# Factorization-machine layer: blocks loaded, summed and split in the place of their low parts, and a reordered first pass

## What was changed

- The buffers `raw`, `xs` and `xs_raw` go. A block of beta or W is loaded into the place in `t_lo` where the low part of an operand will stand, its sums T are made there too, and the low part is written over its own source (`t_lo_in`, a float32 view of the same memory). The same for x in `s_lo` (`s_lo_in`).
- Both halves k of an operand are cast, subtracted and squared by one instruction (1024 elements a partition in place of twice 512). The operands for pass c + 1 take 7 steps in place of 8; in pass 0 they lie in groups 3 to 7 (1, 1, 2, 2 and 1 steps).
- Pass 0 starts with pieces: half of x's blocks of pair 0, B11 in two halves, then the rest. The x of pairs 2 and 3 is loaded at once, that of pairs 4 to 7 as slots come free; GpSimd makes the sums S two pairs ahead.
- Groups 0 and 1 are interleaved: TensorE makes each of the 7 products for both pairs before the next product. Two of the first sums T (T1 and T3) move from GpSimd to VectorE.
- Q has a buffer of its own (`q_in`), filled in the last pass. There are 10 warm-up matmuls in place of 9.

```diff
+SPLIT_FIRST = [B11, B21, T1, T3, B22, T2, T4]
+SPLIT_LATER = [T3, B11, T1, B22, T2, B21, T4]
...
+def steps_in(c, i):
+    if c == 0:
+        return {3: [1], 4: [2], 5: [3, 4], 6: [5, 6], 7: [7]}.get(i, [])
+    return [i] if i else []
...
+        def x_at(p):
+            if p < 2:
+                return s_hi_in[:, HALF - 1 - p, :, :]
+            return s_lo_in[:, p % HALF if p < PAIRS else slot_of(p - PAIRS)[1], :, :]
...
+        def t_at(c, op):
+            if c == 0:
+                return ub[:, :, :] if op == T1 else t_hi_in[:, 1, op, :, :]
+            if c == Q_PASS and op in (B11, B21, B22):
+                return q_in[:, op, :, :]
+            return t_lo_in[:, c % 2, op, :, :]
...
-            load_x(0)
-            load_raw(0)
-            load_raw(1)
-            sp.wait_ge(s_lo_ready, 2)
-            load_x(1)
+            load_x_part(0, 0, x_front_loaded)
+            load_first(B11, 0, b11_loaded[0])
+            load_first(B11, 1, b11_loaded[1])
+            load_x_part(1, 0, x_front_loaded)
+            load_first(B21, None, b21_loaded)
+            load_x_part(0, 1, x_rest_loaded)
+            load_first(B12, None, b12_loaded)
+            load_x_part(1, 1, x_rest_loaded)
+            load_first(B22, None, b22_loaded)
+            load_x(2)
+            load_x(3)
+            load_blocks(1)
             store_s(0)
+            store_s(1)
...
+            for g in range(2):
+                pe.wait_ge(s_hi_ready, s_split_place(g, False))
+                pe.wait_ge(s_lo_ready, s_split_place(g, False))
+                whole(g, g, BANK_A, A11, B11, True, True).then_inc(p1_made, 1)
+            for g in range(2):
+                pe.wait_ge(r1_copied, g + 1)
+                whole(g, g, BANK_A, A12, B21, False, True).then_inc(p2_made, 1)
...
-                nc.vector.tensor_tensor(t_lo[:, slot, t_op, n % 2, :], place,
-                                        as_f32(t_hi[:, slot, t_op, n % 2, :]), ALU.subtract
+            def split_low(c, op, ks=slice(0, KP)):
+                dve.wait_ge(t_hi_ready, t_split_place(c, op, ks.stop - 1))
+                nc.vector.tensor_tensor(t_lo[:, c % 2, op, ks, :], t_at(c, op)[:, ks, :],
+                                        as_f32(t_hi[:, c % 2, op, ks, :]), ALU.subtract
                                         ).then_inc(t_lo_ready, 1)
...
+            split_s(0, 0, front)
+            split_low(0, B11, slice(0, 1))
+            split_low(0, B11, slice(1, 2))
+            split_s(1, 1, front)
+            split_low(0, B21)
+            dve.wait_ge(b12_loaded, 16)
+            sum_first(T1, t_hi_in[:, 1, B12, :, :], t_at(0, B11))
+            split_low(0, T1)
+            split_s(0, 0, rest)
+            dve.wait_ge(b22_loaded, 16)
+            sum_first(T3, t_at(0, B22), t_hi_in[:, 1, B12, :, :])
+            split_s(1, 1, rest)
+            split_low(0, T3)
+            split_low(0, B22)
+            split_low(0, T2)
+            split_low(0, T4)
+            add_r2(0)
+            add_c12(0)
+            split_s(2, 2)
+            add_c21(0)
...
+            sum_s(0)
+            sum_s(1)
+            pool.wait_ge(first_t_summed, 1)
+            pool.wait_ge(b22_loaded, 16)
+            sum_t(0, T2)
+            pool.wait_ge(b21_loaded, 16)
+            sum_t(0, T4)
+            sum_s(2)
```

More of the change, by code:

```diff
@@ L16 @@
 OPS = 7
[L17 to L31, removed]
+WARM_UP = 10
+A11, A12, A22, S4, S1, S2, S3 = range(OPS)
+A21 = S4
+T1, B22, B11, B21, T2, T3, T4 = range(OPS)
+B12 = T1
+SQUARED = [B12, B11, B22, B21]
+W_PASS, Q_PASS = PASSES, PASSES + 1
+SPLIT_FIRST = [B11, B21, T1, T3, B22, T2, T4]
+SPLIT_LATER = [T3, B11, T1, B22, T2, B21, T4]
+SPLIT_Q = [B11, T1, T3, T2, B21, B22, T4]
+SUM_ORDER = [T3, T1, T2, T4]
+SUM_ORDER_Q = [T1, T2, T3, T4]
 def pairs_of(number):
@@ L41, with squares_in, t_split_place, t_sum_place @@
 LINEAR_PAIRS = [3, 2, 0, 1, 4, 5, 6, 7]
-SPLIT_FIRST = [B11, T3, T1, T2, B21, B22, T4]
-SPLIT_LATER = [B11, T3, B21, T1, B22, T2, T4]
-SPLIT_Q = [B11, T1, T3, T2, B21, B22, T4]
+def steps_in(c, i):
+    if c == 0:
+        return {3: [1], 4: [2], 5: [3, 4], 6: [5, 6], 7: [7]}.get(i, [])
+    return [i] if i else []
+def squares_in(i):
+    return {1: [0], 2: [1, 2], 3: [3]}.get(i, [])
+def t_split_place(c, op, k=KP - 1):
+    if c == 0:
+        return 1 + k if op == B11 else SPLIT_FIRST.index(op) + 2
+    if c == Q_PASS:
+        return 8 + OPS * (c - 1) + SPLIT_Q.index(op) + 1
+    return 8 + OPS * (c - 1) + SPLIT_LATER.index(op) + 1
+def t_sum_place(c, op):
+    if c == 0:
+        return {T2: 1, T4: 2}[op]
+    return 2 + 4 * (c - 1) + (SUM_ORDER_Q if c == Q_PASS else SUM_ORDER).index(op) + 1
+def s_split_place(p, rest=True):
+    if p < 2:
+        return p + (3 if rest else 1)
+    return p + 3
+def group_before(g):
+    return {1: 0, 2: 1}.get(g, g)
+def slot_of(l):
+    return (3, 0) if l % 2 == 0 else (2, 1)
 def fm_layer(nc, x_p, beta_p, w_p, bias, out):
@@ L97, in fm_layer @@
         bias_all = ub[:, :, :].rearrange("p a c -> p (a c)")
-        warm_up = r7[:, 0:256].bitcast(bf16)
+        warm_up = r7_main[:, 0:256].bitcast(bf16)
         warm_up_ready = sem("warm_up_ready")
[L101 to L104, removed]
+        x_front_loaded = [sem(f"x_front_loaded{i}") for i in range(2)]
+        x_rest_loaded = [sem(f"x_rest_loaded{i}") for i in range(2)]
@@ L105, in fm_layer @@
+        x_loaded = [sem(f"x_loaded{i}") for i in range(HALF)]
+        b11_loaded = [sem(f"b11_loaded{i}") for i in range(KP)]
+        b21_loaded = sem("b21_loaded")
+        b12_loaded = sem("b12_loaded")
+        b22_loaded = sem("b22_loaded")
+        right_loaded = sem("right_loaded")
+        left_loaded = sem("left_loaded")
+        q_loaded = sem("q_loaded")
         s_stored = [sem(f"s_stored{i}") for i in range(HALF)]
@@ L207, in f_at, with load_first, load_blocks @@
                 return sq[:, :, :, :].rearrange("p r c h -> p r (c h)")
[L208 to L224, removed]
+            return q_in[:, 0:2, :, :].rearrange("p r c h -> p r (c h)")
         @block.sync
         def _(sp):
[L228 to L242, removed]
+            def load_first(op, k, loaded):
+                ks = slice(0, KP) if k is None else slice(k, k + 1)
+                sp.dma_start(t_hi_in[:, 1, op, ks, :], beta_p[0][:, op, ks, :]).then_inc(loaded, 16)
+            def load_blocks(c):
+                source = w_p if c == W_PASS else beta_p[c]
+                sp.dma_start(t_lo_in[:, c % 2, 0:2, :, :], source[:, 0:2, :, :]).then_inc(right_loaded, 16)
+                sp.dma_start(t_lo_in[:, c % 2, 2:4, :, :], source[:, 2:4, :, :]).then_inc(left_loaded, 16)
             def store_s(p):
-                sp.wait_ge(s_hi_ready, p + 2)
-                sp.wait_ge(s_lo_ready, p + 2)
+                sp.wait_ge(s_hi_ready, s_split_place(p))
+                sp.wait_ge(s_lo_ready, s_split_place(p))
                 slot = p % HALF
@@ L257, in load_s, with store_q @@
                              ).then_inc(s_loaded[slot], 16)
[L259 to L265, removed]
+            def store_q(c):
+                sp.wait_ge(q_summed, 4 * (c + 1))
+                part = (c % 4) * PASS_H
+                sp.dma_start(q_kept[:, 1 - c // 4, :, :, part:part + PASS_H], q_part[:, :, :, :]
+                             ).then_inc(q_stored, 16)
             def store_fm(g):
@@ L275, in load_x, with load_x_part @@
             def load_x(p):
-                sp.dma_start(xs[:, 0:4, :], x_p[p]).then_inc(x_loaded, 16)
+                slot = p % HALF if p < PAIRS else slot_of(p - PAIRS)[1]
+                sp.dma_start(x_at(p)[:, 0:4, :], x_p[p if p < PAIRS else LINEAR_PAIRS[p - PAIRS]]
+                             ).then_inc(x_loaded[slot], 16)
+            def load_x_part(p, part, loaded):
+                blocks = slice(2 * part, 2 * part + 2)
+                sp.dma_start(x_at(p)[:, blocks, :], x_p[p][:, blocks, :]).then_inc(loaded[p], 16)
             def store_rows(l):
@@ L349, in _ @@
                 if l == 1:
[L350 removed]
+                    sp.wait_ge(t_lo_ready, t_split_place(Q_PASS, T4))
+                    sp.wait_ge(t_summed, t_sum_place(Q_PASS, T4))
                 if l >= 2:
@@ L398, in whole @@
                 return made
-            def first_group():
-                g, slot = 0, 0
-                early = [(BANK_A, A11, B11), (BANK_D, S3, T3), (BANK_E, S1, T1), (BANK_B, S2, T2)]
-                for k in range(KP):
-                    for place, s_op, t_op in early:
-                        if k == 0 and place == BANK_A:
-                            pe.wait_ge(s_lo_ready, 1)
-                        if k == 0 and place == BANK_D:
-                            pe.wait_ge(s_lo_ready, 2)
-                        made = product(bank(g, place), slot, s_op, 0, t_op, k, k == 0,
-                                       k == KP - 1, split_place(k, t_op))
-                        if k == KP - 1:
```

(255 more changed lines are left out.)

461 lines of the change are left out of this document (146 added, 315 removed).

## What the kernel has to compute

```python
B, N, H, L = (2048, 512, 1024, 8)        # as called; all float32
s   = jnp.einsum('bn,hln->bhl', x, beta)
ssq = jnp.einsum('bn,hln->bhl', x * x, beta * beta)
fm  = 0.5 * jnp.sum(s * s - ssq, axis=-1)
return fm + (x @ W.T + b)                 # [2048, 1024]
```

## Where the time went without the edit

| what | before |
|---|---|
| time, median of 3 runs | 824.69 us |
| the profiled execution | 825.61 us, its span 823.8 us |
| mean granted TensorE clock | 0.973 of full speed |
| TensorE matmul busy | 786.0 us (95%), 3369 matmuls |
| VectorE busy | 521.5 us (63%) |
| ScalarE busy | 397.8 us (48%) |
| GpSimd busy | 411.1 us (50%) |
| DMA | 134.84 MB, mean 164 GB/s |

### Its profile

How to read it: one execution, slowest core, us unless ns; L and a number is a source line. 1 busy time by engine, 2 the same in 40 slices (tenths; PEclk the granted TensorE clock), 3 DMA queues, 4 the chain that set the end, 5 groups by cost and what they waited for, 6 DMA issues and landing times.

```text
span 823.8 us, 9684 instructions
## 1 busy us (share of the span) xinstructions
PE 786.0 (95%) x3369; PEld 641.4 (78%) x3369; DVE 521.5 (63%) x598; ACT 397.8 (48%) x630; POOL 411.1 (50%) x316
## 2 busy tenths in 40 slices
PE   5787889999999999999999999999999998999997
PEld 2566668888888888888888888888888876888886
DVE  6858577668766666666566666666676576444543
ACT  4565554656555555555555555655554542112110
POOL 7556664434344443344433344443354728567764
PEclk6789989999999999999999999999999999999999
DMA  6445654650463256026504541561275146566662
GB/s 242 137 170 194 238 206 165 220 179 13 161 204 153 70 193 229 33 82 220 216 13 160 192 167 36 197 220 72 71 255 212 64 139 236 199 220 235 219 215 102
DMA packets 43713, 134.84 MB, mean 164 GB/s; under 512 B 3601, under 2 KB 24081, under 8 KB 41105
## 3 DMA queue, kind: packets, MB, share of 16 engines
q1 hardware_dynamic: 43664, 134.23, 46.1%
HBM read 100.66 MB, written 33.55 MB: 163 GB/s over the span
## 4 chain that ended last, share of the span: by engine, by line
PE 82%; DVE 2%; DMA 1%; POOL 1%; issue 1%; ACT 0%; SPq 0%; POOLq 0%; ACTq 0%; DVEq 0%
PE bank L382 27%; PE bank L386 27%; PE bank L388 27%; DVE t_lo L627 1%; DMA raw<-beta_p 1%; DMA xs<-x_p 1%; DVE s_lo L656 1%; POOL sq L848 0%; POOL r L843 0%; ACT s_hi L531 0%; POOL ub L797 0%; POOL xs L773 0%; POOL xs L771 0%; DVE r L688 0%; DVE q_part L642 0%
## 5 line engine op out<-in xcount | busy, mean ns | idle before, releaser
L382 PE MATMUL bank<-t_hi,s_hi 128*128 128x512 f32 x1120 | 443.4, 396 | 25.7 <-DVE s_lo L656 20.2
L386 PE MATMUL bank<-t_lo,s_hi 128*128 128x512 f32 x1120 | 442.7, 395 | 6.6 <-DVE t_lo L627 6.5
L388 PE MATMUL bank<-t_hi,s_lo 128*128 128x512 f32 x1120 | 441.4, 394 | 0.0
L382 PEld LDWEIGHTS bank<-t_hi,s_hi 128*128 128x128 f32 x1120 | 214.0, 191 | 75.8 <-DVE s_lo L656 23.6
L386 PEld LDWEIGHTS bank<-t_lo,s_hi 128*128 128x128 f32 x1120 | 213.8, 191 | 53.9 <-DVE t_lo L627 9.8
L388 PEld LDWEIGHTS bank<-t_hi,s_lo 128*128 128x128 f32 x1120 | 214.0, 191 | 44.8
L843 POOL TENSOR_TENSOR r<-r 128x512 f32<-128x512 f32 x64 | 85.5, 1336 | 250.7 <-ACT r L556 250.7
L676 DVE TENSOR_REDUCE sums<-sq 128x128 f32<-128x1024 f32 x128 | 154.7, 1215 | 8.2 <-issue 3.4
L724 DVE TENSOR_TENSOR sq<-bank,r 128x512 f32<-128x512 f32 x64 | 44.1, 690 | 103.3 <-PE bank L388 103.3
L848 POOL TENSOR_TENSOR sq<-r 128x512 f32<-128x512 f32 x64 | 89.7, 1402 | 20.6 <-POOL r L843 10.3
L595 ACT ACTIVATE sq<-bank 128x512 f32<-128x512 f32 x64 | 38.3, 598 | 115.5 <-PE bank L388 115.5
(11 more groups left out here) (69 smaller groups left out, 526.3 us busy)
## 6 DMA issues: line engine op xcount, KB each, us to landing
s_hi<-s_hi_kept SPq DMA_DIRECT2D x34, 896.0 KB, 5.0
s_lo<-s_lo_kept SPq DMA_DIRECT2D x34, 896.0 KB, 7.0
raw<-beta_p SPq DMA_DIRECT2D x9, 1024.0 KB, 6.7
xs<-x_p SPq DMA_DIRECT2D x16, 512.0 KB, 4.3
fm_kept<-sums SPq DMA_DIRECT2D x64, 128.0 KB, 1.8
s_hi_kept<-s_hi SPq DMA_DIRECT2D x8, 896.0 KB, 5.9
s_lo_kept<-s_lo SPq DMA_DIRECT2D x8, 896.0 KB, 7.6
xs<-beta_p SPq DMA_DIRECT2D x6, 1024.0 KB, 5.3
```

Source lines behind the costliest of these rows:

```text
L382: nc.tensor.matmul(to, s_hi[:, slot, s_op, cols], t_hi[:, t_slot, t_op, k, :], start=start, stop=False, skip_group_check=True)
L386: nc.tensor.matmul(to, s_hi[:, slot, s_op, cols], t_lo[:, t_slot, t_op, k, :], start=False, stop=False, skip_group_check=True)
L388: return nc.tensor.matmul(to, s_lo[:, slot, s_op, cols], t_hi[:, t_slot, t_op, k, :], start=False, stop=stop, skip_group_check=True)
```

## On the chip

The edit saved 1.0% of the run time.

The changed kernel takes 816.21 us (median of 4 runs, 814.88 to 817.87), the kernel before 824.77 us beside it (4 runs, 822.69 to 825.35). The ratio is 0.990, with a 95% interval of 0.988 to 0.993: some 8 us faster. That is clear of the noise, but less than the 2% from which a difference counts as faster here; by that measure the outcome is "same", which the forecast gave a chance of 0.02. The profiled execution has a span of 813.8 us, against 823.8, and a mean granted clock of 0.990, against 0.973.

The account below looks back on a forecast made before the run. VectorE was taken to bound the beginning and TensorE the later passes; 824.7 us less 25 in pass 0 and 3 before the linear groups gave 797 us, with 785 to 808 in 8 of 10 cases.

Parts of the forecast that it names:

- interleaving lets TensorE idle less and keep its clock: Groups 0 and 1: TensorE gets 12 matmuls for every beta operand split in place of 6, while VectorE works.
- x loaded and summed ahead takes the 17.2 us of waits away for the most part: First 120 us: TensorE's 7 waits for low parts of x, 17.2 us in all, mostly go.
- VectorE bounds the beginning: 92 us of work, nearly without gaps, end pass 0 at about 100 us: Pass 0: some 92 us of VectorE work sets its length; it ends at about 100 us, before at about 125.
- the two added subtractions: Pass 0: two more VectorE subtractions of 1024 elements, about 3 us each, on top of some 86 us busy.
- the two windows of 10 us that the forecast went by: First 120 us: VectorE busy 9.73 and 10.00 of 10 us, only 10 and 21 matmuls starting, clock 0.50 and 0.58.
- the 25 us forecast for pass 0: Pass 0: the gain from ending at about 100 us where it ended at about 125.
- The forecast's count of 315 work matmuls by 120 us: Kernel before: 315 real matmuls by 120 us and 21 more at full rate put pass 0's end at about 125 us.
- The term of 3 us for the linear groups: Before the linear groups: Q loaded early should give back 3 of the 6.8 us lost at 600 to 700 us.
- The way to slower: Longer steps and in-place buffers make TensorE wait 0.5 us in each of 62 groups, 31 us: about 828 us; slower 0.06.

## Afterwards

### Why the forecast had the direction right and the size wrong

The forecast was 797 us (785 to 808), and 816.2 us were measured: faster, as forecast, but by 8 us and not by 28.

The main cause of the measured gain is the interleaving of the first two groups, as it was built: TensorE makes each product for both groups before the next, and ScalarE's copies are placed to suit. With TensorE making group 0 whole and then group 1, the copies for group 1 behind ScalarE's work for group 0, and all else as changed, the kernel took 824.3 us, a ratio of 1.000 (0.999 to 1.0015) to before; with the interleaving it takes 816.2 us, 0.990. While one operand of beta is prepared, TensorE has 12 matmuls on the one before and not 6: 130 matmuls start in the first 50 us, 85 without it, at a mean granted clock of 0.90 and 0.69. This step of the forecast, that interleaving lets TensorE idle less and keep its clock, held in direction. Its size is less sure, as a late copy alone cost that run a wait of 4.5 us and a low clock behind it; an estimate from its trace gives the order of the products 4 to 8 of the 8 us.

The step "x loaded and summed ahead takes the 17.2 us of waits away for the most part" failed. TensorE waited 17.8 us for the low parts of x, no less. The step had two things wrong.

First, x did not come ahead. Each load stood in the queue behind the stores of another pair: it was issued only when VectorE had split that pair, and landed some 7.1 us after that, with 1.8 MB ahead of it. GpSimd, whose program has its sums of x ahead of the additions for the group under way, stood still for 17.9 us in 4 waits; ScalarE waited for the additions, and TensorE for ScalarE's copy (7.2 us, 0.6 before). With the loads issued ahead of the next pair's stores, and nothing else changed, the kernel took 808.0 us (0.982, 0.980 to 0.983): three of the four loads still took 7.1 us or more to land, but they were issued 6 to 17 us earlier. With the queue left as it is and only GpSimd's additions put ahead of its sums of x it took 810.2 us (0.983, 0.981 to 0.985). In both the waits for the copy fell, to 2.6 and 2.5 us.

Second, a late load was not what made TensorE wait for the low parts of x. With every load in time these waits were still 16.3 us. Of the changed kernel's 17.8 us, 8.0 fall in the first 25 us, before any of these loads is issued, and 6.6 us are one wait that goes back to the store told of in the next paragraph. So even x that is truly ahead does not take the 17.2 us away.

The step "VectorE bounds the beginning: 92 us of work, nearly without gaps, end pass 0 at about 100 us" failed too. The work was somewhat less than forecast, 88 us busy in the first 125 us (the two added subtractions took 1.75 us each, not 3), but it had gaps: 33 of 50 us busy from 50 to 100 us. The kernel before had the same gaps, 33 of 50 us there too; the two windows of 10 us that the forecast went by, with VectorE busy 9.7 and 10.0 us, are not typical of the pass. One gap after the change is a queue again: the store of the first sums of squares stood behind a store that wasn't ready, VectorE waited 4.8 us for it, and TensorE 6.6 us at the next group. With that store and the loads of x both moved ahead in the queue VectorE was busy 43 of those 50 us, TensorE ended pass 0 at 107.6 us where the changed kernel ends it at 118.3, and the kernel took 804.7 us (0.978, 0.976 to 0.980). So of the 25 us forecast for pass 0 the traces show 8.9, and the order of the queue accounts for 10.7 more.

For the rest, some 8 us down to an end at 100, the cause stays open. In the first 25 us TensorE waits 8.0 us for the low parts of x, and its clock is at 0.54 from 20 to 30 us. The busy engine there is GpSimd, 9.8 of 10 us from 10 to 30 us, where the forecast had VectorE's work alone: GpSimd's last sum for pair 1 ends at 21.1 us, ScalarE's cast follows at 21.1, VectorE's subtraction at 22.4, and TensorE goes on at 24.8. Loading the second half of x's first blocks sooner, on top of both reorderings, let GpSimd begin its sums some 2 us sooner and gave no gain that could be measured (0.977, 0.975 to 0.980).

The forecast's count of 315 work matmuls by 120 us is a little high: added windows count a matmul at an edge twice, and the timeline has 307. Pass 0 ended at 127.2 us before, not at 125, which changes little.

The term of 3 us for the linear groups came to 0.7 us: TensorE's waits behind pass 0 are 4.6 us before (3.0 for an operand of x, 1.6 for a copy) and 4.6 us after (3.9 for operands made of Q, 0.7 for a copy). The wait changed its name and kept its size.

The way to slower, longer steps that push VectorE's additions back in every group, did not occur: the changed kernel's lead is 8.9 us at the end of pass 0 and still 8.9 us 49 groups later.

### What to carry to other kernels

A load is only as early as its place in the queue: before counting on a free buffer, look at what is issued just ahead of the load, what that waits for, and how many bytes it is. An engine that works in program order should meet a transfer that may be late behind the work that others wait for, not ahead of it. Where one operand is costly to make at the start and several groups use it, let TensorE use it for two groups before it needs the next, and place the copies that free its banks to suit.

A sum of an engine's busy time is a forecast of a stretch's length only if the engine can work without gaps; look in the trace before whether it works so over the whole stretch, and not only where it is busiest, and follow the ring of waits within one group. A wait also has to be traced to its cause before a term is put on its removal: TensorE waited for the low parts of x nearly as long when every load was in time.

### What the runs showed of the hardware that was not expected

The same subtraction takes very different times in pass 0, by what VectorE does meanwhile. In the kernel after, on GpSimd, 256 elements, two instances, and then the VectorE instruction beside the second (beside the first, from 40.04 to 43.59 us, VectorE was in reductions, which have one input):

```profile
42.03 0.73 POOL L858 TENSOR_TENSOR s_lo_in<-s_lo_in 128x256 f32<-128x256 f32 x1
...
91.78 2.54 POOL L858 TENSOR_TENSOR s_lo_in<-s_lo_in 128x256 f32<-128x256 f32 x1
```

```profile
91.17 2.54 DVE L707 TENSOR_TENSOR s_lo<-s_lo_in,s_hi 128x1792 fp32r<-128x1792 f32 x1 [0.15 <-ACT s_hi L538]
```

The slow one began while VectorE was in its split of x, which ended at 93.71, and itself ended 0.6 us behind that: it seems to have waited for the whole of it. A like one of 256 elements at 10.80 us took 1.72 us beside a split of beta. The Trainium skill, "SBUF — State Buffer", section "Who interferes with whom", says that a VectorE instruction with two inputs in SBUF contends with a GpSimd instruction that reads SBUF, and calls their shared ports an exclusive lock, where the order of issue decides who blocks; this pair of rows agrees with it. It also fits that the sums begun some 2 us sooner gained so little, but that was not tested by itself.
